# Adding the bias b to x on VectorE instead of by accumulating DMAs, and two tiny matmuls per chunk in bf16

### What is the reference?

```python
def gnn(H, adj, W, b):                       # W (8, 256, 32), b (8, 32)
    H_ = einsum('nd,hde->hne', H, W)
    out = einsum('nm,hme->hne', adj, H_) + b[:, None, :]
    return out.transpose(1, 0, 2).reshape(n, 256)

x = x + gnn(layernorm(x), adj, W, b)
# ffn: softmax(xf @ Wg + bg), the best expert e of each row,
#      (relu(xf @ W1[e] + b1[e]) @ W2[e] + b2[e]) * score
x = x + ffn(layernorm(x))
```

### What was edited?

The accumulating DMAs by GpSimd's queue, with their three semaphores, are left out. b is broadcast once into an SBUF tile, and VectorE adds it to the two tiles of a chunk in `x_sb` at the end of each turn of the lead. The flag matmul and the matmul that ends a chunk read the upper halves of the float32 words as bf16, with 128 columns of ones in place of one. The `zeros` tile, which nothing reads, makes room for b.

```diff
@@ -60,7 +60,6 @@
 MASK_PARTS = 4
 
 EARLY_CHUNKS = 8
-XB_AHEAD = 3
 EARLY_K = EARLY_CHUNKS * CT
 EARLY_SLOTS = 9
 LATE_SLOTS = SLOT_TILES - EARLY_SLOTS
@@ -131,7 +130,8 @@
 
         ident = sb("ident", [P, P])
         ones = sb("ones", [P, P])
-        zeros = sb("zeros", [P, D])
+        b_bc = sb("b_bc", [P, D])
+        ones_bf = ones[:, :].bitcast(BF16).rearrange("p (n two) -> p n two", two=2)[:, :, 1]
         earlier = sb("earlier", [P, P])
         w_sb = sb("w_sb", [P, DK, D])
         wg_sb = sb("wg_sb", [P, DK, E])
@@ -157,6 +157,7 @@
         minus_half = sb("minus_half", [P, TILES])
         logits = sb("logits", [P, TILES, E])
         low_any = sb("low_any", [P, 2, CHECK_PARTS])
+        low_bf = low_any[:, :, :].bitcast(BF16).rearrange("p s (i two) -> p s i two", two=2)
         low_top = sb("low_top", [1, 1])
         redo = sb("redo", [1, 1], I32)
 
@@ -278,7 +279,7 @@
         s_H = sem("h_summed")
         s_hi = sem("h_high_and_full_copied")
         s_lo = sem("h_low_copied")
-        s_xb = [sem(f"b_added_to_x{i}") for i in range(XB_AHEAD)]
+        s_xb = sem("b_added_to_x")
         s_gateT = sem("gate_transposed")
         s_gateTs = sem("gateT_in_sbuf")
         s_gatew = sem("gate_rows_stored")
@@ -330,7 +331,7 @@
         s_yb = sem("ffn_sum_read")
         s_done = sem("rows_finished")
         s_out = [sem(f"rows_scattered{i}") for i in range(FFN_RING)]
-        SMALL = 16 * 3
+        SMALL = 16 * 4
 
         def used_tiles(eng):
 
@@ -399,9 +400,9 @@
             pool.dma_start(wg_sb[:, :, :], w_gate).then_inc(s_small, 16)
             pool.dma_start(bg_sb[:, :, :], b_gate.unsqueeze(0).to_broadcast([P, CT, E])).then_inc(s_small, 16)
             pool.dma_start(b1_sb[:, :, :], b1).then_inc(s_small, 16)
+            pool.dma_start(b_bc[:, :], b_gnn.to_broadcast([P, D])).then_inc(s_small, 16)
             chain = Chain(pool, s_pool)
             chain.mark(pool.memset(ident[:, :], 0.0))
-            chain.mark(pool.memset(zeros[:, :], 0.0))
             chain.mark(pool.memset(padding[:, :], 0.0))
             chain.mark(pool.memset(rows[:, :, :, D:ROW], 0.0))
             chain.wait()
@@ -446,16 +447,6 @@
             low_part(CHUNKS - 1)
 
             pool.memset(score_out[:, :, 1], 0.0).then_inc(s_score, 1)
-            def add_b(t):
-                pool.wait_ge(s_xn, t + 1)
-                if t >= XB_AHEAD:
-                    pool.wait_ge(s_xb[t % XB_AHEAD], 16 * (t // XB_AHEAD))
-                pool.dma_start(x_sb[:, t * CT:(t + 1) * CT, :], b_gnn.unsqueeze(1).to_broadcast([P, CT, D]),
-                               accum_op=ALU.add).then_inc(s_xb[t % XB_AHEAD], 16)
-
-            for t in range(XB_AHEAD):
-                add_b(t)
-
             def gather(i, slot):
                 pool.wait_ge(s_rownow, i + 1)
                 pool.nop(nofuse=True)
@@ -499,8 +490,6 @@
                 pool.wait_ge(s_row, c + 1)
                 pool.dma_start(x2_rows[c * CT * P:(c + 1) * CT * P, 0:D + 2].rearrange("(t p) r -> p t r", p=P),
                                rows[:, c % 2, :, 0:D + 2]).then_inc(s_stored[c % 2], 16)
-                if c + XB_AHEAD < CHUNKS:
-                    add_b(c + XB_AHEAD)
                 if c == CHUNKS - 2:
                     for i in range(1, FFN_RING):
                         gather(i, i)
@@ -739,7 +728,7 @@
 
             def flags(c):
                 pe.wait_ge(s_chk, CHECK_PARTS * (c + 1))
-                nc.tensor.matmul(p_S[0:1, 0:CHECK_PARTS], ones[:, 0:1], low_any[:, c % 2, :], start=True, stop=True).then_inc(s_flag, 1)
+                nc.tensor.matmul(p_S[:, 0:CHECK_PARTS], ones_bf, low_bf[:, c % 2, :, 1], start=True, stop=True).then_inc(s_flag, 1)
 
             def learn_redo(c):
 
@@ -754,7 +743,7 @@
                         for k in range(TILES):
                             nc.tensor.matmul(p_agg[slot][:, j, 0:D], adj_f32[buf][:, k, j * P:(j + 1) * P],
                                              h_full[:, k, :], start=k == 0, stop=k == TILES - 1, skip_group_check=True)
-                nc.tensor.matmul(p_y[0:1, 256:257], ones[:, 0:1], ones[:, 0:1], start=True, stop=True).then_inc(s_agg, 1)
+                nc.tensor.matmul(p_y[:, 256:257], ones_bf, ones_bf[:, 0:1], start=True, stop=True).then_inc(s_agg, 1)
 
             def turn_last(n):
                 c = CHUNKS - 2 + n
@@ -972,6 +961,11 @@
                                                    rstd[:, slot, j:j + 1], nmr[:, slot, j:j + 1], ALU.mult, ALU.add)
                 last.then_inc(s_xn, 1)
 
+            def add_b(t):
+                dve.wait_ge(s_xn, t + 1)
+                pair = x_sb[:, bass.ds(t * CT, CT), :]
+                nc.vector.tensor_tensor(pair, pair, b_bc[:, :].unsqueeze(1).to_broadcast([P, CT, D]), ALU.add).then_inc(s_xb, 1)
+
             def turn(t, slot):
 
                 follow = CHUNKS - 1 - t if isinstance(t, int) else CHUNKS
@@ -984,6 +978,7 @@
                     row_variances(t + AHEAD, slot)
                 if follow >= 3:
                     row_shifts(t + 3, (slot + 3) % AHEAD)
+                add_b(t)
 
             def scale_w():
                 bits = norm_top[:, :].bitcast(I32)
@@ -1019,6 +1014,7 @@
             row_means(3, 3)
             row_variances(3, 3)
             dve.wait_ge(s_x[1], 16)
+            dve.wait_ge(s_small, SMALL)
             turn(0, 0)
             with dve.Fori(0, (CHUNKS - 1 - AHEAD) // AHEAD) as r:
                 for u in range(AHEAD):
@@ -1044,7 +1040,7 @@
                 if c >= 2:
                     dve.wait_ge(s_stored[slot], 16 * (c // 2))
                     dve.wait_ge(s_xn2, c - 1)
-                dve.wait_ge(s_xb[c % XB_AHEAD], 16 * (c // XB_AHEAD + 1))
+                dve.wait_ge(s_xb, c + 1)
                 nc.vector.scalar_tensor_tensor(out=r, in0=p_agg[slot][:, :, 0:D], scalar=inv_scale[:, 0:1],
                                                in1=x_sb[:, c * CT:(c + 1) * CT, :], op0=ALU.mult, op1=ALU.add).then_inc(s_free, 1)
                 dve.wait_ge(s_free, c + 3)
```

### What did one profiled run look like?

One profiled execution on the slowest core, in us unless ns is written; L12 is line 12 of the kernel. 1 busy time (PEld: TensorE's weight loads), 2 busy tenths in 40 slices (PEclk: granted clock), 3 DMA queues, 4 the chain that ended last, 5 costly groups with the idle time before them and its releaser, 6 DMA issues.

```text
span 481.2 us, 9436 instructions
## 1 busy us (share of the span) xinstructions
PE 451.9 (94%) x2752; PEld 345.4 (72%) x2753; DVE 240.7 (50%) x934; ACT 211.6 (44%) x413; POOL 147.9 (31%) x253
## 2 busy tenths in 40 slices
PE   6998899989989999989799999999999999999990
PEld 5777788878868888866576667676767676767670
DVE  5883016666665889674386343434343434343430
ACT  1577966656664779332228632323222222222220
POOL 5477222222222042241224233232323233333320
PEclk9999999999989999999999999999999999999997
DMA  8992899999999989999311101000001010101000
GB/s 256 444 427 80 131 323 319 347 306 327 365 403 374 382 288 175 391 346 425 137 25 34 35 22 35 23 26 18 29 18 32 22 32 22 37 22 34 17 15 6
DMA packets 16883, 81.24 MB, mean 169 GB/s; under 512 B 5696, under 2 KB 11126, under 8 KB 13768
## 3 DMA queue, kind: packets, MB, share of 16 engines
q1 hardware_dynamic: 9096, 66.88, 35.8%
q0 software_dynamic: 7744, 13.77, 13.1%
HBM read 74.70 MB, written 7.53 MB: 171 GB/s over the span
## 4 chain that ended last, share of the span: by engine, by line
PE 82%; DVE 6%; DMA 4%; issue 3%; ACT 2%; POOL 1%; DVEq 0%; SPq 0%; POOLq 0%; ACTq 0%
PE p_agg L737 29%; PE p_y L884 22%; PE p_agg L862 22%; PE p_agg L874 5%; DMA x_sb<-x_rows,row_in 3%; DVE stats L946 2%; DVE xn L971 2%; PE p_T L801 1%; ACT arena L575 1%; DMA x_sb<-x 1%; PE p_agg L708 1%; DVE mv L953 1%; DVE nmr L961 1%; PE p_y L684 0%; PE p_S L742 0%
## 5 line engine op out<-in xcount | busy, mean ns | idle before, releaser
L737 PE MATMUL p_agg<-arena 128*128 128x256 f16 x1352 | 154.8, 275 | 4.2 <-issue 3.5
L737 PEld LDWEIGHTS p_agg<-arena 128*128 128x128 bf16 x1352 | 131.0, 99 | 18.8 <-issue 1.4
L884 PE MATMUL p_y<-arena,reuse 128*128 x496 | 117.4, 380 | 0.7 <-issue 0.7
L862 PE MATMUL p_agg<-arena,x_sb 128*128 x256 | 115.5, 594 | 0.2 <-issue 0.2
L884 PEld LDWEIGHTS p_y<-arena,reuse 128*128 128x128 f32 x496 | 91.7, 190 | 24.3 <-issue 14.6
L575 ACT ACTIVATE arena<-arena 128x1664 bf16<-128x1664 uint16 x52 | 82.7, 1590 | 42.0 <-DMA arena<-adj 37.9
L463 POOL DMA_INDIRECT x_sb<-x_rows,row_in x33 | 34.4, 1044 | 159.6 <-DVE reuse L1280 152.2
L862 PEld LDWEIGHTS p_agg<-arena,x_sb 128*128 128x128 f32 x256 | 46.1, 190 | 46.5 <-issue 46.4
L631 ACT ACTIVATE reuse<-p_agg,b_now 128x128 f32<-128x128 f32 x124 | 35.4, 368 | 39.4 <-PE p_agg L874 39.4
L1262 DVE COPY reuse<-p_agg 128x512 f32<-128x512 f32 x32 | 22.1, 691 | 60.8 <-PE p_agg L862 60.7
L1275 DVE TENSOR_TENSOR reuse<-p_y,x_sb 128x256 f32<-128x256 f32 x31 | 13.2, 425 | 77.8 <-PE p_y L884 77.0
(11 more groups left out here) (164 smaller groups left out, 370.7 us busy)
## 6 DMA issues: line engine op xcount, KB each, us to landing
arena<-adj SPq DMA_DIRECT2D x13, 3328.0 KB, 13.7
arena<-w_exp SPq DMA_DIRECT2D x8, 2048.0 KB, 11.2
x_rows<-rows POOLq DMA_DIRECT2D x13, 258.0 KB, 7.7
x_sb<-b_gnn POOLq DMA_DIRECT2D x13, 256.0 KB, 8.7
x_sb<-x SPq DMA_DIRECT2D x1, 2304.0 KB, 13.0
x_sb<-x SPq DMA_DIRECT2D x1, 1024.0 KB, 5.1
x_sb<-b SPq DMA_DIRECT2D x1, 1024.0 KB, 16.1
x_sb<-x_rows,row_in POOLq DMA_INDIRECT x33, 2.8
```

The lines of the kernel that those rows point to most:

```text
L737: nc.tensor.matmul(p_agg[c % 2][:, j, 0:D], adj_half[c % ADJ_BUFS][:, k, j * P:(j + 1) * P, 1], h_parts[:, k, part, :], start=k == 0 and p ...
L862: last = nc.tensor.matmul(p_h[:, n * 512:(n + 1) * 512], fxT[:, k, :], arena[:, bass.ds(at + (k * HID + n * 512), 512)], start=k == 0, sto ...
L884: last = nc.tensor.matmul(p_y[:, 0:D], hT_sb[:, j, :], arena[:, bass.ds(at + (DK * HID + j * D), D)], start=j == 0, stop=j == HB - 1)
```

### What were the times without the change?

| | before |
|---|---|
| median of 3 runs (range) | 487.78 us (485.92 to 492.07) |
| profiled execution, its time | 482.93 us |
| profiled execution, its span | 481.2 us |
| busy: PE, PEld, DVE, ACT, POOL | 94%, 72%, 50%, 44%, 31% |
| chain that ended last: PE, DVE, DMA, issue | 82%, 6%, 4%, 3% |
| queue q1 (adj, x, weights): bytes, share of 16 engines | 66.88 MB, 35.8% |
| queue q0 (GpSimd's DMAs): bytes, share of 16 engines | 13.77 MB, 13.1% |
| `x_sb<-b_gnn` accumulating DMAs | 13, 256 KB each, 8.7 us from issue to landing |

### What was expected?

The prediction took VectorE to pace the lead and TensorE, now and then the adj load, the aggregation. Its sum was 487.8 + 7 - 4 - 1.7 = 489.1 us; it forecast 488.5 us, 482 to 496 for 8 in 10.

### Faster or slower?

Run time stayed within half a per cent, down by 0.48%.

| | after |
|---|---|
| median of 20 runs (range) | 484.48 us (482.26 to 486.74) |
| the kernel before, 20 runs beside it | 487.57 us (484.15 to 493.78) |
| ratio, 95% interval | 0.9952 (0.9932 to 0.9972) |
| profiled execution, its time, its span | 486.26 us, 484.4 us |
| busy: PE, PEld, DVE, ACT, POOL | 93%, 71%, 51%, 44%, 28% |

The change made the kernel faster by 0.5%, about 2.3 us. The two profiles can't be subtracted from each other: the profiled execution of before (482.93 us) is quicker than every one of its 20 timed runs, and that of after lies near the top of its range. The traces are read stage by stage, and the sizes come from the timed runs.

What follows compares the result with a forecast made beforehand.

Steps and rivals of the forecast that it cites:

- +7 for the lead: Lead, paced by VectorE: ten of thirteen additions, at 0.65 to 0.75 us each, lie on the path, adding 7 us.
- -4 for the lighter DMA load: Aggregation: dropping thirteen accumulating DMAs gives back some 4 of 6 us lost to waits taken for late adj chunks.
- -1.7 for the tiny matmuls: Aggregation: one pass in place of two saves half of at most 3.4 us of gaps, 1.7 us.
- The way to a much slower kernel that was named: Lead: additions take about 1.5 us beside GpSimd, TensorE's clock drops, about 501 us; slower by over 2% given 0.10.
- the waits named: Aggregation: waits from 96.25 to 97.91 and 132.94 to 135.62, together 4.3 us, taken for late adj chunks.
- the estimate was 1 us: Aggregation: leaving out the accumulating DMAs of 256 KB frees an estimated 1 us of DMA time per chunk.
- The bound: Aggregation: the 0.13 us gap around the flag, with a second per chunk, is worth at most 3.4 us over thirteen chunks.

### Why was the prediction wrong?

Forecast was 488.5 us, by a sum of +7 for the lead, -4 for the lighter DMA load and -1.7 for the tiny matmuls (the sum came to 489.1; no reason is given for the 0.6 us between). Measured was 484.48 against 487.57 us, ratio 0.9952 (0.9932 to 0.9972): inside the range of 482 to 496, but on the other side of no change. **The gain comes from the tiny matmuls. With these alone the kernel took 484.26 us (ratio 0.9933, 0.9903 to 0.9963); with b on VectorE alone 487.75 us (ratio 1.0004, 0.9967 to 1.0041), since what the lead loses is got back without the accumulating DMAs.** Two terms of the sum failed by their size: the lead's +7 measured +4.7, and the tiny matmuls' -1.7 measured -3.3. With the DMAs' -3.8 that makes -2.4 us in place of +1.3. The three sizes are differences along one chain of kernels, so they must add up to the measured ratio; the independent check is the kernel with b on VectorE alone, for which 4.7 - 3.8 would give +0.9 us, and +0.2 was measured, with an uncertainty of 1.8.

*VectorE paces the lead, ten additions of 0.7 us lie on the path: +7.* The mechanism was right, the term too large. The flag matmul adds up the checks of a chunk, and the first came 4.4 us later (57.30 against 52.88). Moving the thirteen additions out of the lead into VectorE's idle time, with nothing else to wait for them, gave 480.75 us and took the ratio from 0.9952 to 0.9855, which is 4.7 us. Two things were missed. An addition lasted 0.69 us, near the estimate, but lengthened a turn of 2.05 us by only 0.48, and some stops of VectorE in the early turns were filled: 3.0 us in all. And 1.4 us came from nothing that the prediction had: the load of b counts on the semaphore ahead of TensorE's gate transposes, so these, and VectorE's copy behind them, came late (the copy at 15.58 us against 14.19). The way to a much slower kernel that was named, additions of 1.5 us and a lower clock in the lead, did not come: the granted clock was 1.00 over the first 60 us. The lesson in sizes: on a paced engine the cost of one more operation is the growth of its period, not its duration.

*Two waits ahead of the flag are late adj chunks; the lighter DMA load gives back 4 us.* The size came true by luck, on a wrong reading. Taking the accumulating DMAs away, with the lead not delayed and the tiny matmuls changed, was worth 3.8 us (0.9933 to 0.9855), with an uncertainty of about 2. But nothing shows the waits named to be for adj, and of the two only the first went: with b on VectorE alone TensorE's stop in chunk 4 was gone, while the one at chunk 7 still lasted 1.93 us and the 88 matmuls behind it still took 11.38 us. At chunk 7 ScalarE's check, which follows the load, was long over; timeline of ScalarE before, the last of the four parts, then TensorE's stop ahead of that chunk's flag:

```profile
125.95 1.59 ACT L575 ACTIVATE arena<-arena 128x1664 bf16<-128x1664 uint16 x1
127.45 0.18 ACT L575 ACTIVATION_READ_ACCUMULATOR arena<-arena 128x1 f32 x1
```

```profile
131.13 1.81 PE L737 MATMUL p_agg<-arena 128*128 128x256 f16 x15
135.23 0.27 PE L737 MATMUL p_agg<-arena 128*128 128x256 f16 x1 [2.28 <-issue]
135.43 0.19 PE L742 MATMUL p_S<-low_any,ones 128*1 128x4 f32 x2
```

The check ended at 127.6 us; the stop lasted from 132.9 to 135.2, and one matmul of the aggregation still stood between it and the flag. The other wait, at 96.70 us, stands two matmuls behind a flag, where nothing is waited for. The stop at chunk 7 is in every trace taken, ahead of the 772nd matmul from the start of the aggregation (float32 halves counted singly), 0.3 to 2.3 us long, with or without the DMAs. The other stops in the aggregation up to 160 us that nothing explains stand at fixed counts too: ahead of the 453rd matmul in both kernels with the accumulating DMAs (1.21 and 0.91 us) and in no other, of the 636th or the 954th in three traces (0.2 to 0.5 us). What the DMAs did cost is elsewhere: with them, and the tiny matmuls changed, the load of one adj chunk took 20.9 us in place of 18.0, and the flag of chunk 9 waited 1.9 us for its check; the stop in chunk 4, of 0.9 us there, went with them too. The DMA time was also under-sized: the estimate was 1 us of all 16 engines per chunk, by bytes, but the software queue's share fell from 13.1% to 7.2% of the span, (0.131 x 481.2 - 0.072 x 484.4) / 13 = 2.2 us per chunk that their packets took.

*The gaps around the tiny matmuls bound their worth to 3.4 us, half of it comes: -1.7.* The bound was wrong. The change saves 0.40 us per chunk on TensorE (11.81 to 11.41), 5.2 us over thirteen undisturbed chunks, more than the bound: the two gaps of 0.13 us were not all, since the runs of 16 and 88 matmuls behind them were 0.08 us longer each. At the end 3.3 us arrive (ratio 0.9933), with an uncertainty of 1.5; how much of that is the shorter period is not shown. The traces show where some of the period's gain can stay: TensorE waits 3.2 us for the first gathered rows in the last chunk, where it waited 0.46 to 2.5 us in the three kernels with float32, and behind that wait 14 matmuls took 2.65 us in place of 1.69, with the granted clock at 0.66 on the mean from 205 to 210 us.

*Which part of the tiny matmuls pays is settled only in part.* The three kernels with bf16 (128 columns, one column, issued twice) came to 0.9952, 0.9951 and 0.9955; the two with float32 (one column, 128 columns) to 1.0004 and 0.9982, all with b on VectorE. So the type pays. For the width no gain is shown: in bf16 one column puts the chunk period back to 11.76 us with no loss at the end, and in float32 the two intervals overlap. That the time saved by the width is taken up by the wait for the first gathered rows fits the traces: against the kernel with bf16 and one column the changed kernel was 2.2 to 2.3 us ahead at the last flag (197.69 us against 199.87 and 200.03), but only 0.4 to 0.5 us at the first expert (211.53 against 212.01 and 211.94); TensorE idled 1.5 to 1.8 us there with one column, 3.2 us with 128, and 2.7 us with the bf16 matmuls issued twice. Whether the rest of the type's gain is its share of the period (0.05 us per chunk with one column, 0.23 with 128) or the shorter stop at chunk 7 and the clock behind it stays open: issuing the bf16 matmuls twice brought the stop back to 2.2 us without a loss that could be measured, and parts of 1 us are below the intervals.

Clock: behind the stop of 2.28 us before, 88 matmuls took 11.38 us in place of 9.71, with the granted clock at 0.94 on the mean from 120 to 150 us, so in part at 1.2 of 2.4 GHz; behind the stop of 0.92 us in the changed kernel it stayed at 1.00. With b on VectorE alone it fell to the same 0.94 behind a stop of 1.93 us. Behind a stop of 2.17 us with the bf16 matmuls issued twice, and of 1.72 us with float32 and 128 columns, it stayed at 1.00 as well, so the length of the stop alone doesn't settle it.

On the tiny matmuls, the Trainium skill's page "TensorE: Matmul & The Clock Gate", section "Weight-path perf modes — Fast Weight Load (FWL) and DoubleRow", says that the fast weight load is on for 128 weights of a type other than float32. The traces agree in that only bf16 with 128 columns left no gap (11.41 us per chunk against 11.64 and 11.76 with one condition broken); no run shows the mode itself.

On the stop at a fixed place, the page "Runtime: NRT & Kernel Launch" of the Trainium skill, section "Instruction fetch mechanics", says that an engine's instructions are brought in block by block by DMA, and that a branch to code outside the window has to wait for it. The traces agree as far as they go: the places follow the count of TensorE's matmuls, and a packet of 0.02 MB moved on an instruction queue between 132.0 and 132.9 us before, another between 95 and 96 us, ahead of the stop at 96.70. But seven such packets moved from 95 to 140 us, and behind five of them TensorE did not stop. Whose code it was isn't shown, so that the stop is code loading isn't shown either.

### What carries over to other kernels?

An operation added to an engine that paces a stage costs the growth of its turn, which can be less than its duration (here 0.48 of 0.69 us); look first for a stretch where that engine idles: the same additions there made the kernel 0.97% faster than in the lead. A load that joins a semaphore others wait for can delay them: here it cost 1.4 of the lead's 4.4 us. Before a gap is put down to a DMA, check that what waits for the DMA (here ScalarE's check) ended after the gap began. And the gap around a small instruction is no bound on its price: compare the runs of matmuls on either side of it with and without it (here 0.08 us each).

### What did the runs show of the hardware?

A float32 matmul with one column between wide ones costs more than its record. Timeline of TensorE's weight loads before, the flag's:

```profile
60.75 0.09 PEld L742 LDWEIGHTS p_S<-low_any,ones 128*1 128x1 f32 x2 [0.21 <-issue]
```

and the same load after the change, with no idle time in front:

```profile
64.66 0.10 PEld L731 LDWEIGHTS p_S<-low_any,ones 128*128 128x128 bf16 x1
```

One column loads in only about a fifth less time than 128 in bf16 (79 to 83 ns against 97 to 98), and leaves 0.21 us without a weight load in front.

TensorE's stops that no wait explains stand at the same counts of matmuls in every kernel that has them (453, 636, 772, 954), as said above.

Thirteen accumulating DMAs of 256 KB into SBUF took about 2.2 us of all 16 DMA engines each, as said above. A DVE addition of 128x512 in float32 took 0.69 us in the lead and 10.82 / 13 = 0.83 us on the mean behind it, partly beside GpSimd's last subtractions.
